# A graph network kernel: GIN one-hots by tensor_scalar, another order in the first layer norm, and counting with one matrix of ones

### What does this kernel compute?

```python
h = jnp.maximum(_layernorm(x, axis=-1), 0.0)
x = x + _L0_gnn_ref(h, L0_gnn_weight, L0_gnn_hop_logits, src, dst, edge_weight)
h = jnp.maximum(_layernorm(x, axis=-1), 0.0)
x = x + _L1_gnn_ref(h, edge_index, L1_gnn_eps, ...)
```

### What was edited?

Three things change. The one-hots of GIN are made by eight tensor_scalar per group, each with one value per partition. In the first layer norm DVE makes the scales of chunk c in the turn of chunk c, ACT normalises chunk c in its own turn, between the copy of the columns of c - 1 and that of the support of c - 2, and TensorE transposes chunk c ahead of the product of c - 1. The count uses one matrix of ones (a column of a small constant, repeated) instead of `before` and `not_before`.

```diff
--- before.py
+++ after.py
...
+        ones_h = sb("ones_h", [P, 2], BF16)
...
+            pool.memset(ones_h[:, :], 1.0).then_inc(consts_made, 1)
...
                 if 0 < c <= CHUNKS:
-                    norm(0, c - 1, (c - 1) % 2, tiles_of(c - 1))
                     cols_out(c - 1)
+                if c < CHUNKS:
+                    norm(0, c, c % 2, tiles_of(c))
                 if c > 1:
                     support_out(c - 2)
...
-            dve.wait_ge(consts_made, 12)
-            for c in range(CHUNKS + 1):
-                if c < CHUNKS:
-                    if c >= 2:
-                        dve.wait_ge(ln_h[0], c - 1)
-                    dve.wait_ge(x_in[c % 4], 16 * (c // 4 + 1))
-                    ln_stats(0, c, c % 2, tiles_of(c))
-                    for t in range(c * OH_A // CHUNKS, (c + 1) * OH_A // CHUNKS):
-                        make_bins(t)
+            dve.wait_ge(consts_made, 13)
+            for c in range(CHUNKS):
+                if c >= 2:
+                    dve.wait_ge(ln_h[0], c - 1)
+                dve.wait_ge(x_in[c % 4], 16 * (c // 4 + 1))
+                ln_stats(0, c, c % 2, tiles_of(c))
+                for t in range(c * OH_A // CHUNKS, (c + 1) * OH_A // CHUNKS):
+                    make_bins(t)
                 if c == 1:
...
-                if c > 0:
-                    ln_scales(0, c - 1, (c - 1) % 2, tiles_of(c - 1))
+                ln_scales(0, c, c % 2, tiles_of(c))
...
-                loc = dst_loc[:, bass.ds(g * GT, GT)].unsqueeze(2).to_broadcast([P, GT, WIN])
-                nodes = iota[:, 0:WIN].unsqueeze(1).to_broadcast([P, GT, WIN])
-                dve.tensor_tensor(onehot[:, q % 2], nodes, loc, ALU.is_equal).then_inc(onehot_ready, 1)
+                for t in range(GT):
+                    last = dve.tensor_scalar(onehot[:, q % 2, t, :], iota[:, 0:WIN], dst_loc[:, bass.ds(g * GT + t, 1)],
+                                             None, ALU.is_equal)
+                last.then_inc(onehot_ready, 1)
...
-            for c in range(CHUNKS):
+            def support(c):
                 q = c % 2
-                pe.wait_ge(ln_h[0], c + 1)
-                if c >= 2:
-                    pe.wait_ge(h_cols, c - 1)
-                turn(0, c, tiles_of(c), q).then_inc(h_turned, 1)
                 pe.wait_ge(h_cols, c + 1)
...
+            for c in range(CHUNKS):
+                pe.wait_ge(ln_h[0], c + 1)
+                if c >= 2:
+                    pe.wait_ge(h_cols, c - 1)
+                turn(0, c, tiles_of(c), c % 2).then_inc(h_turned, 1)
+                if c > 0:
+                    support(c - 1)
+            support(CHUNKS - 1)
...
                 for half in range(2):
-                    for n, part in enumerate((before, not_before)):
-                        mm = pe.matmul(bank(6 + half, HALF), part[:, :], bins_of(t, half), start=(t == 0 and n == 0),
-                                       stop=(t == BT - 1 and n == 1))
+                    mm = pe.matmul(bank(6 + half, HALF), ones_h[:, 0:1].to_broadcast([P, P]), bins_of(t, half),
+                                   start=(t == 0), stop=(t == BT - 1))
```

More of the change, by code:

```diff
@@ L1735, in turn @@
                 return mm
-            pe.wait_ge(consts_made, 12)
+            pe.wait_ge(consts_made, 13)
             pe.wait_ge(ends_made, 1)
```

### What does the profiler show before the change?

How to read it: one execution, slowest core, us unless ns; L and a number is a source line. 1 busy time by engine, 2 the same in 40 slices (tenths; PEclk the granted TensorE clock), 3 DMA queues, 4 the chain that set the end, 5 groups by cost and what they waited for, 6 DMA issues and landing times. The chain is left out here.

```text
span 4577.7 us, 49606 instructions
## 1 busy us (share of the span) xinstructions
PE 3346.8 (73%) x15961; PEld 2728.8 (60%) x15961; DVE 1886.7 (41%) x3858; ACT 797.4 (17%) x1968; POOL 2710.4 (59%) x2704
## 2 busy tenths in 40 slices
PE   5767677777777767777777774566666665998998
PEld 4347655555555555656656664555555554887887
DVE  5898733333333323333333331112122223556765
ACT  4047500000000000000000000000000001555756
POOL 0048677777777767777777775777777776001000
PEclk9779899999999999999999996877777777999999
DMA  4000033333333343333333334433333333223313
GB/s 132 6 1 6 26 108 110 110 110 114 109 109 109 113 96 109 110 110 111 112 109 109 113 107 119 125 104 102 101 101 102 101 101 96 83 98 123 104 60 112
DMA packets 187131, 443.82 MB, mean 97 GB/s; under 512 B 49101, under 2 KB 96513, under 8 KB 180713
## 3 DMA queue, kind: packets, MB, share of 16 engines
q0 software_dynamic: 126464, 336.63, 25.4%
q1 hardware_dynamic: 60501, 105.26, 6.7%
HBM read 382.22 MB, written 59.49 MB: 96 GB/s over the span
## 5 line engine op out<-in xcount | busy, mean ns | idle before, releaser
L1853 PE MATMUL ps<-work 128*128 128x256 f32 x6912 | 1625.2, 389 | 573.5 <-DMA work<-table_hop,idx 573.5
L769 POOL DMA_INDIRECT work<-table_hop,idx x1728 | 1650.5, 955 | 555.8 <-issue 523.1
L1853 PEld LDWEIGHTS ps<-work 128*128 128x128 f32 x6912 | 1296.5, 192 | 900.3 <-DMA work<-table_hop,idx 481.1
L814 POOL DMA_INDIRECT work<-table_gin,idx x832 | 822.7, 989 | 283.2 <-issue 238.2
L1928 PE MATMUL ps<-work 128*128 128x128 f32 x3328 | 580.9, 346 | 432.8 <-DMA work<-table_gin,idx 398.2
L1928 PEld LDWEIGHTS ps<-work 128*128 128x128 f32 x3328 | 534.6, 252 | 504.9 <-DMA work<-table_gin,idx 365.8
L1398 DVE TENSOR_SCALAR work<-iota,w_hi,edge_buf 128x256 f32<-128x256 bf16 x1728 | 580.3, 408 | 18.2 <-issue 17.1
L1510 DVE TENSOR_TENSOR sum_b<-sum_b,ps 128x256 f32 x104 | 43.9, 422 | 881.1 <-PE ps L1928 881.1
L919 ACT COPY idx<-w 128x8 int32 (+1 forms) x216 | 42.1, 197 | 1945.7 <-PE ps L1853 1905.9
L1410 DVE TENSOR_TENSOR sum_b<-sum_b,ps 128x512 f32 x108 | 74.3, 688 | 717.3 <-PE ps L1853 717.3
L1410 DVE TENSOR_TENSOR big<-big,ps 128x512 f32 x108 | 74.3, 688 | 691.5 <-PE ps L1853 691.5
(11 more groups left out here) (223 smaller groups left out, 2693.1 us busy)
## 6 DMA issues: line engine op xcount, KB each, us to landing
work<-table_hop,idx POOLq DMA_INDIRECT x1728, 2.7
z_dram<-sum_b SPq DMA_DIRECT2D x24, 1024.0 KB, 3.9
sum_b<-z_dram SPq DMA_DIRECT2D x24, 1024.0 KB, 5.0
work<-table_gin,idx POOLq DMA_INDIRECT x832, 2.7
big<-x SPq DMA_DIRECT2D x12, 512.0 KB, 6.0
table_hop<-work SPq DMA_DIRECT2D x12, 512.0 KB, 2.9
table_hop<-sum_b SPq DMA_DIRECT2D x12, 512.0 KB, 3.4
x_dram<-big SPq DMA_DIRECT2D x12, 512.0 KB, 3.3
```

Of the source, the lines that this page charges most:

```text
L769: pool.indirect_dma_start(hop_rows[:, par, t, :], None, table[n], bass.IndirectOffsetOnAxis(idx[:, k % HR, t:t + 1], 0)).then_inc(rows_in[ ...
L814: pool.indirect_dma_start(rows[:, par, t, :], None, table[2], bass.IndirectOffsetOnAxis(idx[:, q, t:t + 1], 0)).then_inc(rows_in[par][half ...
L1853: mm = pe.matmul(ps[:, HWIN * par + b, 0:D], hot[:, par, t, b * P:(b + 1) * P], hop_rows[:, par, t, :], start=(t == 0), stop=(t == GT - 1))
```

### How long did it take before?

| | |
|---|---|
| median of 3 runs | 4581.24 us (4580.98 to 4587.9) |
| the profiled execution | 4579.41 us |
| its span | 4577.7 us |
| first to last gather start, hops | 554.4 to 2746.8 us |
| first to last gather start, GIN | 2773.6 to 3855.3 us |
| PE, DVE, ACT, POOL busy | 73%, 41%, 17%, 59% |

### Faster or slower?

Faster: a run takes 1.5% less time than it did.

The changed kernel took 4514.39 us (median of 4 runs, 4512.35 to 4516.15), the kernel before in the same comparison 4583.12 us (4580.98 to 4587.9): a ratio of 0.985, 95% interval 0.984 to 0.986. The forecast was 4516 us, the range 4503 to 4540. The span of the profiled execution fell from 4577.7 to 4510.5 us, by 67.2 us.

What follows compares the result with a forecast made beforehand. It took POOL's gather issue to bound GIN and a loop through all engines the first layer norm. Gains of 30.6 + 20 + 13 = 63.6 us off 4579.4 gave 4516 us, range 4503 to 4540.

Steps and rivals of the forecast that it cites:

- Part 1: GIN one-hots by eight tensor_scalar: gathers on POOL stretch less, gain 30.6 us, bounds 20 to 35.6.
- the hops' small excess: Hop gathers beside tensor_scalar one-hots: 15.8 us over the median in 216 groups, scaled to about 5 us left in GIN.
- Rival 1: GIN: the tensor_scalar hold POOL as the tensor_tensor did, a loss of 14 us, 4560 us; chance 0.07.
- Rival 3: GIN: the stretch does not come from L1499 and the gathers stay as they are, 4546 us; chance 0.03.
- Rival 4: GIN: one-hot block lasts 2.66 us without a gap for POOL, a loss of 135 us, 4681 us; chance 0.02.
- Part 2: First layer norm: new order in the turn makes TensorE the bound, gain 20 us, bounds 1 to 24.
- rival 2: First layer norm: TensorE's clock falls in the denser loop, gain 1 instead of 20 us, 4535 us; chance 0.12.
- Part 3: Count: one matmul of ones replaces a pair, 104 instead of 208, so DVE is last; gain 13 us, bounds 0 to 13.5.

Runs made afterwards that it cites:

- e1: Changed kernel with GIN's one-hots made by one tensor_tensor per group again; 4546.1 us, ratio 0.992.
- e2: Changed kernel with each GIN group's eight one-hots made by eight tensor_tensor instead of eight tensor_scalar; 4524.23 us, ratio 0.987.
- e3: Changed kernel plus one unused one-input tensor_scalar of 1236 columns on DVE behind each group's one-hots in GIN; 4555.62 us.
- e4: Changed kernel plus one unused two-input tensor_tensor of 618 columns on DVE behind each group's one-hots in GIN; 4541.49 us.
- e9: Changed kernel unaltered, timed once more beside a further variant; 4516.49 us, ratio 0.985.
- e7: Changed kernel with two bins in each layer norm turn instead of two or three, the other six made behind the loop; 4517.11 us.
- e5: Kernel before with only the count changed to one matrix of ones; 4572.58 us, ratio 0.997.
- e10: Changed kernel with two bins a layer norm turn and the work on the reach moved behind the loop, more rounds; 4505.23 us, ratio 0.983.

### Why was the prediction right?

**What bounds GIN** was read rightly: POOL's issue, with the stretch of its gathers beside L1499. e1 shows it by undoing this part alone.

**Part 1** was sized 30.6 us and measured 31.7. The stretch that is left is 790.8 - 832 x 0.946 = 3.7 us (5 forecast), the block 1.66 us in the median (1.7 forecast). The reason given was only half of it. The prediction put the hops' small excess down to the kind of operation, and took it over; e2 shows that most of the gain is had with the old kind, if it is cut in eight. That 5 came near 3.7 is in part luck: in the trace of before some 6 of the hops' 15.8 us are six gathers held for about 1 us each by instructions of 1.2 to 1.3 us with two inputs (L1419, L1425), which are no one-hots at all. Rival 1 (the new ones hold POOL as the old one did) fell, but not because a tensor_scalar can't: e3's does, and more than a tensor_tensor. Rival 3 fell with e1 and e4.

**Rival 4's price** used a law that doesn't hold, a wait that grows with the square of the instruction. From the earlier trace rows it would give e4's instruction 35.6 x (0.79 / 1.22)^2 = 15 us, and e4 measured 25.2. Chance doesn't give the price either. With a gather every 1.25 us, an instruction that begins at random against it and the first 0.13 us of the gather free, 102 x (0.79 - 0.13)^2 / (2 x 1.25) = 18 us would be held in e4, and 104 x (1.22 - 0.13)^2 / (2 x 1.25) = 49 us by the old one-hot, which held 35.6. One is too low, the other too high: the instructions don't begin at random against the gathers, and a price for one length can't be scaled to another. With the starts as they are in the traces the sum comes out (24.6 and 36.3 us, above). The rival's other premise, that POOL gets no gap in a block of eight, is wrong as well: e2 and the changed kernel show that it does.

**Part 2** was sized 20 us and measured 23.4. The start was right (28.6 forecast, 28.61 measured), to the hundredth by luck, as TensorE began at 29.78 us in the other trace of this kernel (e9). The first support took 5.22 us, not 5.76, and ended at 40.6, 1.0 us earlier than forecast. From there to TensorE's end it took 49.9 us (90.55 - 40.60) and not 53.3: the step that failed is the turn, priced at 1.09 + 3.72 = 4.81 us. It was 4.56 us in the mean and 4.65 in the pair shown (9.29 us for the two turns of bn_stats from 65.66 to 74.95), because a support took 3.62 us, the transposes 1.04 to 1.09, and the two overlap at their seam. And it was not TensorE that set the turn, as the prediction had it, but DVE, "closely followed" the other way round: the turns of after are 4.17 and 5.12 us long (65.66, 69.83, 74.95), one bin of 0.9 us apart, as DVE has two bins in the one and three in the other; its rows there show no wait for another engine, TensorE's show 0.34 us ahead of the transposes, and in e7 the turn fell when DVE had less to do. TensorE's own turn is 4.33 us. The late bins begin 3.7 us behind TensorE's end, where 3.3 were forecast. The busy times of after, in the columns of the earlier trace rows, show how close the engines are (PE, PEld, DVE, ACT; what DVE lacks to 40 us are short gaps between its own instructions):

```profile
45.00:85.00 40.00, 38.77 (x213) 33.57 (x212) 36.71 (x110) 34.89 (x60) 0.00 (x0) 1.00 0.34 118
```

It shows too that **rival 2** fell: the granted clock was 1.00 in the denser loop, where it had been 0.83 in the earlier trace rows.

**Part 3** was sized 13 us and measured 12.5. DVE's wait ahead of the seeds is 1.00 us, where the sum had 0.5 and the last part "under 1". That DVE is now last was right; e5 gives 13.2 us for it alone. A slip without weight: 62 matmuls in 10 us are 0.161 us each, not 0.165; the 34.5 us from TensorE's end at 114.43 to the count's end, which the sum used, are right.

**The sum** was 63.6 and the span fell by 67.2. The difference is part 2's 3.4, part 1's 1.1, part 3's -0.5, and -0.5 of stages that the change doesn't touch (the hops ran 1.8 us longer, the gap behind them 1.1 us shorter). Why the hops ran longer was not tried; in the eleven traces of the experiments, with the same hops, they take 2193.8 to 2198.0 us from first to last gather start (2196.1 in e5, which has the old layer norm and the old one-hots), so it may be no more than the scatter of single traces. That the forecast of 4516 us lies within 2 us of the median is in part luck too: it started from the profiled run of before, 4579.4, where the median in this comparison was 4583.1. By the medians the gain was 68.7 us.

### What carries over to other kernels?

Where GpSimd issues gathers one behind the other, look in the timeline at each DVE instruction beside them that has two inputs or runs at twice the rate: cut it into pieces of 0.3 us (tried here with two inputs, not at twice the rate), or give it one plain input, and the gathers pass. In a loop through all engines, first take away what makes one engine wait for the next within a turn, then price the turn of each engine by its own rows; with three of them within 10% the step that is worth most may be to start the loop earlier, as e10 did. A price measured at one length of an instruction can't be scaled to another: add up, over the starts in the timeline, what is left of the instruction 0.13 us behind each gather's start.

### What did the runs show that was not expected?

One tensor_scalar with one input, at twice the rate, held POOL's gathers more (40.3 us in 102 groups) than a tensor_tensor as long (25.2), since it also stops gathers that are already running; a reduce of 0.89 us held none (0.1). Eight tensor_tensor of 0.283 us cost 5.4 us more than eight tensor_scalar, where one of 1.2 us costs 32.3. The 3.7 us that are left in the changed kernel come from both, the pieces and what else runs on DVE there: by their ends in its trace, 39 gathers that end 0.82 us behind a piece of the one-hots have grown by 2.7 us together, and 8 that end so behind a tensor_tensor with two inputs (L1530) by 1.2. So short pieces of tensor_scalar hold a little as well, 0.07 us a gather.
